# A four-layer decoder kernel: GpSimd's pieces of one sublayer divided, and a new written order of all pieces of two interleaved streams

## The edit

In `L2Xattn.pool_program` two yields are added, so that the two mask pieces end before the wait for the input. All five strings of `RUNS` are written anew; the new ones have no repeating pattern. The diff is cut to the first and last lines of the strings:

```diff
         eng.tensor_scalar(k.keymask[s][:], k.keymask[s][:].bitcast(I32), 0.0, -1.0, ALU.is_equal, ALU.mult)\
            .then_inc(u.gps.sem, u.gps.one("masked"))
+        yield
         eng.wait_ge(u.gps.sem, u.gps.at("masked"))
         eng.tensor_scalar(k.keymask[s][:], k.keymask[s][:], 1.0, None, ALU.add)\
            .then_inc(u.gps.sem, u.gps.one("keymask"))
         eng.tensor_scalar(k.fill0[s][:], k.fill0[s][:].bitcast(I32), 0.0, -1e9, ALU.is_equal, ALU.mult)\
            .then_inc(u.gps.sem, u.gps.one("fill"))
+        yield
         u.input_ready(eng)
         eng.tensor_scalar(k.b("t4", s), k.b("cn", s), k.weight("l2x_gkv"), k.weight("l2x_bkv"),
                           ALU.mult, ALU.add).then_inc(u.gps.sem, u.gps.one("kvn"))
...
 RUNS = dict(
-    sp="113245324532453333",
-    pe="21231141412242415151213141211243413411111111111111221212122226132221e2111312112111418211e1222221212121212222"
...
-        "151311111112112133131211244313212211113131113131123122111111111111122323533121211z0r",
-    act="223124113122713131112121113221121122112122323641721311647c1111211133321142131111z031332132312112412161221331"
...
-        "413151221331134413192111151119241111251211241112132132112131313332211221322242221z0d",
-    dve="1144447413h311531221123313c19111211271232341712233211121111111112111211121111111121111a151614111131132312362"
...
-        "114122133211j321121z0z0n",
-    pool="113322332233223311")
+    sp="1132453121241121113511222112",
+    pe="21231141412242415151213141211243415151111211121222261314121111111171114211131211211112b111a14121212121222121"
...
+        "1321141121421l",
+    act="22312411312271313111212111322172121231341321125122131141237c1111211133333122121111z0631141411111334131421212"
...
+        "211244132111421121322113412327141172111a11132411131114121511181134143242224222423234511415112312271h",
+    dve="1144447413h31162631361112111c234126123234133932111111111111111131111211121112111e141515114113231236215121425"
...
+        "2c11111a532353535353522131331213112112371a3541121111811311321112131z02",
+    pool="1155225312125312125511")
```

More of the change, by code:

```diff
@@ L2860 @@
-    pool="113322332233223311")
+    sp="1132453121241121113511222112",
+    pe="21231141412242415151213141211243415151111211121222261314121111111171114211131211211112b111a14121212121222121"
+        "212212122411212242131612133212112361133211122113426221121211221111511132423261313111211221231215133212111331"
+        "111114333111123242132111111112211132113331133111111111111114121211111221421121212211421133212121124431421321"
+        "232311131311232221111121114121511121222413111112241121212314122211111111121311111112121224111121118233232222"
+        "232221222221214122212121221222161111111114131411141125111123611232111221134262211212122311125111313212333141"
+        "313121411231323335333232111111224313213211313111313141221211121113111611131122421111112322521133233323334321"
+        "414122243122131123231123231122112211112121111111322413212143214231111111212312122111212424211415123314123122"
+        "212322222325223111311222513113151713111122113262113411132112436221121212231112511132323111211112311112311222"
+        "421221212221121111121215133212111311111124431121311121114223112221132113121111121112111311111322423121211131"
+        "121112333333313121223421421413231123231113222241515121111111222523121111212212514113141214291114223162111312"
+        "11242413111111111111111231112122327112221e112131131215111212231112226113361113211322242241112221241311214161"
+        "116321211226111372121114161221111112111112131113132413111312111122222411333333433343332111111224251213131113"
+        "1321141121421l",
@@ new lines @@
+    act="22312411312271313111212111322172121231341321125122131141237c1111211133333122121111z0631141411111334131421212"
+        "312324131921111421262424411212111112321122321122112112222111221124121111312114724231133132122521141a31221112"
+        "313111231377212114121211122412113132512l44113311232411111131111124z04133612112121141312112113244442524232122"
+        "123213111323511231115131221322341314123221187244222232126123131213221113121111141112112114213136219413113333"
+        "111212222p12112374221111121121311343c314z0713321334311112624241319211115122113142122112131211211221122132122"
+        "1322112311131311421242423212325113212126182113131221523322443211551221231413341223116o44173134233132121121u1"
+        "211244132111421121322113412327141172111a11132411131114121511181134143242224222423234511415112312271h",
@@ new lines @@
+    dve="1144447413h31162631361112111c234126123234133932111111111111111131111211121112111e141515114113231236215121425"
+        "3216355111313111142511134342232312321121f112223111212111625212g391231613141122122221111224322123311111411125"
+        "114311121131111131131131121111331131211431332d1a115214g16111111112125142124124162112261125152a35211712211322"
+        "1121331k1211a1b1211713142112131122233115h131112131112141213131112151812311141g423321211111221425111532163351"
+        "1131311114251113434223231611232193418112111131111211412131113111n33133333437323212326232211143a2118112721125"
+        "2116221121121111151733j1211a1b15514213432613221131581121122g11291125152211331631h1121211111h112121432647a123"
+        "1321122111322113a13111213111214112211261131111141e3282111214224441411131311115111124211113422323161123111114"
+        "811121112121112121221121112131631133d11191141111111122343316131411221212121211212252217351111131111222111212"
+        "21121211211112143311121433512p3111j1111111122132434335112133162312111925311g13336221161163311111211111111111"
+        "111111111111181122111511372221111642811221126121122111114111213111115163211111111111111a15496243111112172332"
+        "161222411112111211311115111525231115212142123511111331215131811163215334181121m22214263333132821193a25121473"
+        "2c11111a532353535353522131331213112112371a3541121111811311321112131z02",
```

## The computation

```python
x = x + _L0_attn_ref(_layernorm(x, axis=-1), ...)
x = x + _L0_xattn_ref(_layernorm(x, axis=-1), ctx_1024, ...)
x = x + _L0_ffn_ref(_layernorm(x, axis=-1), ...)
...
x = x + _L2_xattn_ref(_layernorm(x, axis=-1), ctx_1024, mask_BxS2_ik0, ...)
...
x = x + _L3_ffn_ref(_layernorm(x, axis=-1), ...)
```

```python
xn = layer_norm(x, g_x, b_x)
kvn = layer_norm(kv, g_kv, b_kv)
q = (xn @ w_q).reshape(B, N1, HEADS, HEAD_DIM).transpose(0, 2, 1, 3)
kv_proj = (kvn @ w_kv).reshape(B, N2, 2, HEADS, HEAD_DIM).transpose(2, 0, 3, 1, 4)
k, v = (kv_proj[0], kv_proj[1])
attn = jnp.einsum('bhqd,bhkd->bhqk', q, k) * SCALE
attn = jnp.where(mask == 0, MASK_FILL, attn)
attn = jax.nn.softmax(attn, axis=-1)
out = jnp.einsum('bhqk,bhkd->bhqd', attn, v)
return out @ w_proj + b_proj
```

## Baseline

| What | Value |
|---|---|
| median time of 3 runs | 2921.54 us |
| the profiled execution: time, span | 2918.34 us, 2916.5 us |
| mean granted TensorE clock | 0.923 |
| busy: TensorE / VectorE / ScalarE / GpSimd | 2648.1 / 1678.2 / 1257.1 / 140.9 us |
| chain that ended last | TensorE 79%, VectorE 11%, ScalarE 7% |
| GpSimd's wait for x ahead of `kvn` (L1673) | 781.3 us in 8 waits, longest 108.9 us |

### Profiler output for the unedited kernel

How to read it: one execution, slowest core, us unless ns; L and a number is a source line. 1 busy time by engine, 2 the same in 40 slices (tenths; PEclk the granted TensorE clock), 3 DMA queues, 4 the chain that set the end, 5 groups by cost and what they waited for, 6 DMA issues and landing times.

```text
span 2916.5 us, 51446 instructions
## 1 busy us (share of the span) xinstructions
PE 2648.1 (91%) x21914; PEld 1541.1 (53%) x21914; DVE 1678.2 (58%) x3574; ACT 1257.1 (43%) x2062; POOL 140.9 (5%) x116
## 2 busy tenths in 40 slices
PE   5998889999999898999999989999998998899987
PEld 2555355555564544555555454565656463455554
DVE  3337774646547576464554748646555666856443
ACT  3353445444443534544435252544444434354421
POOL 0000110100000101010000010100000010101000
PEclk9989899989989988989999999898999998999986
DMA  5001000001000100000100010000010001000000
GB/s 192 2 1 63 7 2 10 1 15 62 11 5 1 69 1 10 1 7 10 63 14 1 1 69 1 10 2 10 10 63 10 1 1 66 2 1 1 1 4 4
DMA packets 16708, 58.78 MB, mean 20 GB/s; under 512 B 9568, under 2 KB 9696, under 8 KB 15072
## 3 DMA queue, kind: packets, MB, share of 16 engines
q1 hardware_dynamic: 16336, 53.27, 5.0%
q10 hardware_dynamic: 144, 2.22, 0.2%
HBM read 53.38 MB, written 2.10 MB: 19 GB/s over the span
## 4 chain that ended last, share of the span: by engine, by line
PE 79%; DVE 11%; ACT 7%; issue 2%; POOL 0%; DVEq 0%; ACTq 0%; POOLq 0%
PE psum L2386 12%; PE psum L2397 6%; PE psum L2205 4%; PE psum L217 3%; PE psum L2199 3%; PE psum L211 3%; PE psum L1463 3%; PE psum L1450 3%; PE psum L506 2%; PE psum L528 2%; PE psum L1418 2%; PE psum L489 2%; PE psum L479 2%; DVE tmp L2446 2%; PE psum L881 2%
## 5 line engine op out<-in xcount | busy, mean ns | idle before, releaser
L2386 PE MATMUL psum<-h,moe_weights 128*128 128x512 f32 x768 | 362.5, 609 | 19.9 <-DVE tmp L2446 16.3
L2386 PEld LDWEIGHTS psum<-h,moe_weights 128*128 128x128 f32 x768 | 139.2, 193 | 178.6 <-issue 134.5
L2352 DVE SCALAR_TENSOR_TENSOR tmp<-psum,tmp 128x128 f32<-128x128 f32 x448 | 125.4, 344 | 156.0 <-PE psum L2397 139.1
L2397 PEld LDWEIGHTS psum<-moe_weights,tmp 128*128 128x128 f32 x1536 | 180.6, 193 | 29.2 <-issue 16.6
L2397 PE MATMUL psum<-moe_weights,tmp 128*128 128x128 f32 x1536 | 186.4, 278 | 7.7 <-DVE tmp L2446 7.4
L2446 DVE TENSOR_TENSOR tmp<-tmp,psum 128x1536 f32<-128x1536 f32 x64 | 112.3, 1755 | 86.3 <-PE psum L2386 86.3
L2205 PE MATMUL psum<-tmp,consts 128*128 128x512 f32 x256 | 145.1, 652 | 17.9 <-DVE tmp L2323 17.4
L2319 DVE TENSOR_TENSOR_SCAN tmp<-tmp 128x512 f32<-128x512 f32 x128 | 156.4, 1222 | 3.2
L240 ACT ACTIVATE tmp<-psum 128x512 f32<-128x512 f32 x104 | 61.5, 595 | 206.0 <-PE psum L211 205.8
L182 ACT ACT_TABLE_LOAD x105 | 134.7, 1283 | 20.3 <-PEq L2915 18.5
L217 PE MATMUL psum<-tmp,consts 128*128 128x512 f32 x208 | 119.2, 663 | 24.5 <-ACT tmp L240 24.5
(11 more groups left out here) (369 smaller groups left out, 4979.7 us busy)
## 6 DMA issues: line engine op xcount, KB each, us to landing
moe_weights<-moe_d SPq DMA_DIRECT2D x4, 4612.0 KB, 13.4
moe_weights<-moe_d SPq DMA_DIRECT2D x4, 4120.0 KB, 13.5
weights<-weights_d SPq DMA_DIRECT2D x1, 2243.0 KB, 18.2
weights<-weights_d ACTq DMA_DIRECT2D x1, 2164.0 KB, 11.9
tmp<-x_t SPq DMA_DIRECT2D x8, 256.0 KB, 2.8
c<-ctx_t SPq DMA_DIRECT2D x8, 256.0 KB, 3.2
ctok<-ctx_tok SPq DMA_DIRECT2D x8, 256.0 KB, 6.7
fill<-mask SPq DMA_DIRECT2D x32, 64.0 KB, 2.7
```

What stands on the lines that cost most here:

```text
L2386: mm = eng.matmul(k.psum[s][c][:], k.weight("l2f_w1" if name == "u" else "l2f_w3")[:, at:at + 128], k.b("h", s), start=True, stop=True)
L2397: mm = eng.matmul(k.psum[s][3][:, t * 128:(t + 1) * 128], k.b(f"t{9 + c}", s)[:, t * 128:(t + 1) * 128], k.weight("l2f_w2")[:, at:at + 128 ...
```

## Forecast, written ahead of the run

TensorE, busy 91% of the span, bounds the kernel and loses time by waits and clock. GpSimd nothing, the end about 30 us, elsewhere 30 to 45 us: 60 to 75 us gained, so 2855 us, range 2790 to 2915.

## On the chip

Run time went up by 1.0%.

The kernel became slower: 2940.28 us as the median of 5 runs, 1.010 times the kernel before (95% interval 1.0075 to 1.0125), whose median of 5 runs taken beside it is 2909.16 us. The profiled execution took 2948.5 us, its span is 2946.7 us, that is 30.2 us more than the span before.

A forecast was written before the change was run, and what follows sets the result against it.

The forecast's parts named there:

- nothing from GpSimd: Dividing GpSimd's pieces lets mask work be issued before the long input wait; alone given nothing, GpSimd being 5% busy.
- a shorter end: Last stretch, about 2803 to 2917 us, one stream alone: about 60 us move beside the other stream, gaining about 30 us.
- a better order elsewhere: Outside the end: the new order wins a tenth to a fifth of clock loss and waits, 30 to 45 us.
- the clock's loss: Outside the end: about 0.07 of 2800 us, some 190 us at most, lost by TensorE's clock.
- 2.5% more idle time: Slower case: pieces ahead of late inputs block both streams and the clock falls; about 2960 us; slower by over 0.5%: 0.15.

## Review

### Why the prediction was wrong

The forecast was 2855 us, a gain of 60 to 75 us from three terms: nothing from GpSimd, about 30 us from a shorter end, and 30 to 45 us from a better order elsewhere. The kernel took 2940.28 us, 1.010 times the kernel before, which took 2909.16 us beside it.

**The main cause.** In the body of the program, the first 90% of TensorE's work, the new written order makes TensorE wait more than the old one, and the slower clock that goes with the waits costs about as much again. At 90% of TensorE's work the new order is 57.9 us behind, 25.7 us as idle time and 32.2 us as longer busy time of the same matmuls. That the order does it is shown by the changed kernel with the old order put back from 28% to 57% of the work and all else left new: it took 2915.01 us, 0.9978 of the kernel before where the whole change has 1.010. The other way round, the old kernel with the new order only in a stretch of the second turn took 2938.77 us, slower by 0.66%, 19 us; its trace has 9.9 us more idle time and 9.2 us more busy time of TensorE in that stretch.

**What bounds the kernel.** That TensorE does, and that it loses time by waits and by its clock, was right: it is busy 91% of the span before and 90% after, and of the 30.2 us that the span grew 13.2 us are its idle time and 17.0 us longer busy time of the same matmuls.

**GpSimd.** The forecast gave the division of GpSimd's pieces nothing by itself. That held: with GpSimd's order of before the divided pieces run exactly as the undivided ones. Its use was misread, though. It does not serve to issue mask work early: in two turns it lets stream 0's pieces for layer 3 pass stream 1's wait for its input. No instruction waits for those pieces in either trace. The two kernels with the new order in one stretch alone have GpSimd's order of before and still lost 19 and 17 us, so GpSimd's order does not make the loss there.

**The end.** That the streams end closer together was read rightly from the last characters of the strings (62 pieces of one stream before, 21 after). The time with one stream alone fell from 119.3 to 47.3 us and the last tenth of the work from 329.9 to 302.2 us, 27.7 us against a forecast of 30. That the two agree is in part luck: 72 us of one stream alone went away and not the 60 us of the forecast. And the forecast took this as a net gain. To end together, the stream behind has to catch up, and that costs elsewhere: with the old order up to 90% of the work and the new one behind it the kernel took 2910.94 us, a gain of 9 us only (ratio 0.9969, 0.9945 to 0.9992). There the last 5% of the work took 170.9 us instead of 188.3 us, and the 5% ahead of them 153.5 us instead of 141.6 us.

**The body: the step that failed.** The forecast let the new order win a tenth to a fifth of the clock's loss (190 us) and of the waits (150 us), 30 to 45 us. No row stood behind that share; it rested on the size of what there was to win. Nor does the sum come out, since a tenth to a fifth of 340 us is 34 to 68 us, and the waits were larger than said: between 150 and 2850 us of the span before TensorE idles for 215.5 us. Instead of the gain the runs showed a loss of 57.9 us up to 90% of the work. That a loss is there says nothing about whether a new order removes it. With the new order up to 90% of the work and the old one behind it the kernel took 2979.7 us, 1.0203 of before, so without the new end the change costs 59 us. The forecast did name the way it went, pieces put ahead of inputs that come late and a clock that falls with the waits. It priced it at 2.5% more idle time, some 73 us; 25.7 us, 0.9%, were enough to lose the end's gain and more, because the clock took a similar amount once more.

**Waits or the clock.** Of this loss the waits are the steady part. For two stretches of equal work, profiled four times in the old order and three times in the new one, in kernels that differ elsewhere, the time and the idle time of TensorE in it (us):

| Share of the work | old order | new order |
|---|---|---|
| 30% to 35%, time | 138.1, 141.7, 140.9, 138.2 | 156.5, 156.6, 153.9 |
| of it idle | 10.6, 10.4, 10.6, 10.6 | 15.3, 15.3, 14.6 |
| 35% to 40%, time | 154.3, 145.0, 148.3, 154.3 | 159.2, 155.1, 164.0 |
| of it idle | 13.8, 14.6, 13.9, 13.8 | 22.2, 21.3, 22.7 |

Idle time comes back within 1.4 us with the order, whatever kernel it stands in. The time moves by up to 9.3 us for the same order, and what moves is the length of the matmuls. That waits bring the slower clock was tested by itself: six waits of 3.9 us added to the old order, 23.6 us in all, at places where TensorE was granted 1.0, cost 53 us (2976.73 us, ratio 1.0182). Over 6 us behind each of them the granted clock was 0.50 or 0.72, and the four matmuls L468 right behind the first took 3.62 us instead of 1.94 us. So waits do bring the lower clock here; how many microseconds each brings is less sure, since in that trace other waits shrank and the first 5% of the work, ahead of all six, were already 9.6 us longer. The Trainium skill, page "TensorE: Matmul & The Clock Gate", Part 1, says that the throttled state is the default and that activity releases it; the trace agrees, with the 3.62 us behind a 3.92 us wait.

**What stays open.** Which of the moved pieces bring the waits, and why the new order was laid out so, was not tried. The third stretch, 57% to 90% of the work, lost 22.4 us in one profile and 15.7 us in another with the same order, and was not taken apart; a part of it may be the price of bringing the streams together.

### What to carry to other kernels

Price a new order of in-order engines stretch by stretch: for each pair of parts that will run side by side, ask which engine waits and what fills the wait; an amount that could be won is no forecast. A shorter end was paid for, in part, where the streams are brought together, so count it net: 9 us here of 27.7. And where a wait of TensorE lets the clock fall, count more than the wait: 25.7 us of added idle time came with 32.2 us of longer matmuls, and 23.6 us of added waits cost 53 us.

### What the runs showed of the hardware

With one and the same order the clock differs from run to run: the stretch from 35% to 40% of the work took 154.3 us in one profile and 145.0 us in another with 13.8 and 14.6 us of idle time. With the old order 90% of the work were done 16.6 us earlier in a second profile (at 2570.0 instead of 2586.6 us). The Trainium skill, page "TensorE: Matmul & The Clock Gate", Part 1, calls the number of slow matmuls at a kernel's start variable from run to run; the traces agree, with 168.5 us in one profile and 178.1 us in another for the first 5% of the work in one order, and the 9.3 us above show such a change in the middle of the kernel too. Differences of some 10 us in the clock's part of one profile should therefore not be read as an effect of a change, while differences in the idle time of a stretch of 150 us can be from a few microseconds on: it came back within 1.4 us.

Waits need not be long: in the changed kernel, where one stream passes from layer 3 into the next turn, waits of 0.8 to 1.3 us, one behind another, stood beside matmuls at the lower level (2.07 us for two matmuls L211 that take 1.02 to 1.13 us at the upper one). That these short waits caused the lower level was not tested; the waits that were added for a test were 3.9 us long.
